# Six transformer layers on one chip: Wo and the first value's chunk of W1 split into high and low parts, floor on GpSimd, queues in a new order

### Which function is being tuned?

```python
for i in range(DEPTH):                                    # DEPTH = 6
    x = attn_layer(shift_tokens(x), Wqkv[i], q_scale[i], k_scale[i], Wo[i]) + x
    x = ffn_layer(shift_tokens(x), ln_g[i], ln_b[i], W1[i], b1[i], W2[i], b2[i]) + x

def attn_layer(x, Wqkv, qs, ksc, Wo):                     # 16 heads of 64
    q, k, v = split(x @ Wqkv)                             # 512 -> 3 x 1024
    q, k = l2norm(q) * qs, l2norm(k) * ksc                # l2norm: t / max(norm(t), 1e-12)
    q = q * cos * scale + rotate_half(q) * sin * scale
    k = k * cos / scale + rotate_half(k) * sin / scale
    return local_attention(q, k, v) @ Wo                  # causal softmax(8 q k^T) v; 1024 -> 512

def ffn_layer(x, g, bln, W1, b1, W2, b2):
    a, gate = split(layernorm(x, g, bln) @ W1 + b1)       # 512 -> 2 x 1365
    return a * gelu(gate) @ W2 + b2                       # 1365 -> 512
```

### What does the change do?

Chunks 6 and 7 (Wo) and 9 (the first value's chunk of W1) are split as well, so of a layer only chunk 8 and W2 stay unsplit (in the first layer k, q and v too). For this the mixed values are themselves kept as a high part (ScalarE, from the bank) and a low part (VectorE), in place of one copy. GpSimd takes the floor of the sums of squares, which VectorE took. The copies of the turned probabilities all go to ScalarE. The lists of all four engines are in a new order; steps can stand between any two pieces of a product. Ahead of the feed-forward 8 matmuls keep the clock where 12 did, and the first gate's bias row comes ahead of the turns of the normed rows. Which bank a turn uses, and which engine's semaphore tells that it is read, are now derived from the lists.

```diff
-ATTENTION_PE = (("product", "k0"), ("product", "q0"), ("product", "k1"), ("product", "q1", ("turn", 0)), ("scores", 0),
-    ("product", "v0"), ("turn", 1), ("product", "v1", ("turn_probs", 0), ("scores", 1)), ("values", 0), ("out", 0, 0),
-    ("turn_probs", 1), ("out", 0, 1, ("values", 1)), ("out", 1, 1), ("out", 1, 0))
-FFN_PE = (("gate", 0), ("value", 0), ("gate", 1), ("turn", 0), ("value", 1), ("gate", 2), ("turn", 1), ("value", 2),
-    ("out", 0), ("turn", 2), ("out", 1), ("out", 2))
-ATTENTION_TURNS = ("q0", "k0", "q1", "k1", "p0a", "p0b", "m0a", "m0b", "p1a", "p1b", "m1a", "m1b")
-ATTENTION_ACT = (("rows", 0), ("rows", 1), ("rows", 2), ("keys", 0), ("rows", 3), ("high", 0, 10, 0), ("high", 0, 10, 1),
-    ("exp", 0, 0), ("exp", 0, 1), ("values", 0), ("keys", 1), ("probs", 0), ("high", 0, 11, 0), ("exp", 1, 0), ("values", 1),
-    ("exp", 1, 1), ("high", 0, 11, 1), ("probs", 1), ("mix", 1, 0), ("high", 0, 12, 0), ("high", 0, 12, 1), ("high", 0, 13, 0),
-    ("high", 0, 13, 1))
-FFN_ACT = (("x_high",), ("high", 1, 0, 0), ("gelu", 0), ("high", 1, 0, 1), ("high", 1, 1, 0), ("high", 1, 1, 1), ("high", 1, 2, 0),
-    ("gelu", 1), ("high", 1, 2, 1), ("hidden", 0), ("high", 1, 3, 0), ("high", 1, 3, 1), ("gelu", 2), ("hidden", 1),
-    ("high", 1, 4, 0), ("high", 1, 4, 1), ("hidden", 2), ("high", 1, 5, 0), ("high", 1, 5, 1))
-ATTENTION_DVE = (("straight", 0), ("sums", 0), ("floor", 0), ("rotate", 0), ("straight", 1), ("sums", 1), ("floor", 1),
-    ("scale", 0), ("rotate", 1), ("straight", 2), ("sums", 2), ("floor", 2), ("queries", 0), ("rotate", 2),
-    ("straight", 3), ("sums", 3), ("floor", 3), ("max", 0, 0), ("negate", 0, 0), ("max", 0, 1), ("negate", 0, 1),
-    ("scale", 1), ("rotate", 3), ("invert", 0, 0), ("divide", 0, 0), ("queries", 1), ("invert", 0, 1), ("divide", 0, 1),
-    ("probs", 0), ("low", 0, 10, 0), ("max", 1, 0), ("negate", 1, 0), ("max", 1, 1), ("negate", 1, 1), ("mix", 0, 0),
-    ("mix", 0, 1), ("low", 0, 10, 1), ("invert", 1, 0), ("divide", 1, 0), ("invert", 1, 1), ("divide", 1, 1), ("probs", 1),
-    ("low", 0, 11, 0), ("mix", 1, 1), ("low", 0, 11, 1))
-FFN_DVE = (("x_low",), ("low", 0, 12, 0), ("low", 0, 12, 1), ("low", 0, 13, 0), ("low", 0, 13, 1), ("hidden", 0), ("low", 1, 0, 0),
-    ("low", 1, 0, 1), ("low", 1, 1, 0), ("low", 1, 1, 1), ("hidden", 1), ("low", 1, 2, 0), ("low", 1, 2, 1), ("hidden", 2),
-    ("low", 1, 3, 0), ("low", 1, 3, 1), ("low", 1, 4, 0), ("low", 1, 4, 1), ("low", 1, 5, 0), ("low", 1, 5, 1))
-ATTENTION_POOL = (("sines", 0), ("power", 0), ("sines", 1), ("power", 1), ("sines", 2), ("power", 2), ("sines", 3),
-    ("power", 3))
+ATTENTION_PE = (("turn_x", 1), ("product", "k0"), ("product", "q0"), ("product", "k1"), ("product", "q1", (1, "turn", "q", 0),
+    (3, "turn", "k", 0)), ("scores", 0), ("product", "v0"), ("product", "v1", (2, "turn", "q", 1), (2, "turn", "k", 1), (2,
+    "probs", 0, 0), (2, "scores", 1), (2, "probs", 0, 1)), ("values", 0, 0), ("values", 0, 1), ("out", 0, 0, (2, "probs", 1,
+    0)), ("probs", 1, 1), ("out", 0, 1, (3, "values", 1, 0), (3, "values", 1, 1)), ("out", 1, 1), ("out", 1, 0, (2, "shift")))
+FFN_PE = (("gate", 0), ("value", 0), ("gate", 1), ("value", 1), ("gate", 2, (1, "hidden", 0)), ("value", 2), ("down", 0, 0, (2,
+    "hidden", 1)), ("down", 0, 1), ("down", 1, 0, (1, "hidden", 2)), ("down", 1, 1), ("down", 2, 0), ("down", 2, 1), ("turn_x",
+    0))
+ATTENTION_ACT = (("high", 0, 6, 0), ("rows", 0), ("rows", 1), ("high", 0, 6, 1), ("rows", 2), ("high", 0, 7, 0), ("copy", "k0"),
+    ("rows", 3), ("exp", 0, 0), ("exp", 0, 1), ("copy", "k1"), ("copy", "p0a"), ("values", 0), ("copy", "p0b"), ("exp", 1, 0),
+    ("mix_high", 0, 0), ("exp", 1, 1), ("mix_high", 0, 1), ("values", 1), ("high", 0, 7, 1), ("copy", "p1a"), ("copy", "p1b"),
+    ("mix_high", 1, 0), ("mix_high", 1, 1), ("high", 0, 9, 0), ("high", 0, 9, 1), ("high", 0, 10, 0), ("high", 0, 10, 1),
+    ("high", 0, 11, 0))
+FFN_ACT = (("x_high",), ("high", 0, 11, 1), ("high", 0, 12, 0), ("high", 0, 12, 1), ("high", 0, 13, 0), ("high", 0, 13, 1),
+    ("gelu", 0), ("high", 1, 0, 0), ("high", 1, 0, 1), ("high", 1, 1, 0), ("high", 1, 1, 1), ("high", 1, 2, 0), ("high", 1, 2,
+    1), ("gelu", 1), ("hidden", 0), ("gelu", 2), ("high", 1, 3, 0), ("high", 1, 3, 1), ("hidden", 1), ("high", 1, 4, 0),
+    ("high", 1, 4, 1), ("high", 1, 5, 0), ("hidden", 2), ("high", 1, 5, 1))
+ATTENTION_DVE = (("straight", 0), ("sums", 0), ("rotate", 0), ("straight", 1), ("rotate", 1), ("sums", 1), ("scale", 0),
+    ("copy", "q0"), ("straight", 2), ("sums", 2), ("rotate", 2), ("straight", 3), ("max", 0, 0), ("max", 0, 1), ("negate", 0,
+    0), ("negate", 0, 1), ("low", 0, 6, 0), ("rotate", 3), ("invert", 0, 0), ("scale", 1), ("divide", 0, 0), ("sums", 3),
+    ("copy", "q1"), ("invert", 0, 1), ("divide", 0, 1), ("max", 1, 0), ("negate", 1, 0), ("low", 0, 6, 1), ("max", 1, 1),
+    ("negate", 1, 1), ("low", 0, 7, 0), ("invert", 1, 0), ("divide", 1, 0), ("mix_low", 0, 0), ("invert", 1, 1), ("mix_low", 0,
+    1), ("divide", 1, 1), ("low", 0, 7, 1), ("mix_low", 1, 0), ("mix_low", 1, 1))
+FFN_DVE = (("low", 0, 9, 0), ("x_low",), ("low", 0, 9, 1), ("low", 0, 10, 0), ("low", 0, 10, 1), ("low", 0, 11, 0), ("low", 0,
+    11, 1), ("low", 0, 12, 0), ("low", 0, 12, 1), ("hidden", 0), ("low", 0, 13, 0), ("low", 0, 13, 1), ("low", 1, 0, 0), ("low",
+    1, 0, 1), ("low", 1, 1, 0), ("hidden", 1), ("low", 1, 1, 1), ("hidden", 2), ("low", 1, 2, 0), ("low", 1, 2, 1), ("low", 1,
+    3, 0), ("low", 1, 3, 1), ("low", 1, 4, 0), ("low", 1, 4, 1), ("low", 1, 5, 0), ("low", 1, 5, 1))
+ATTENTION_POOL = (("sines", 0), ("floor", 0), ("sines", 1), ("power", 0), ("floor", 1), ("sines", 2), ("power", 1), ("floor",
+    2), ("sines", 3), ("power", 2), ("floor", 3), ("power", 3))
+LN_CLOCK = (8, 2, 2)
+
+def turns_of(steps):
+
+    names = {"turn_x": "x{}", "turn": "{}{}", "probs": "p{}{}", "values": "m{}{}", "hidden": "h{}"}
+    flat = [each for kind, *rest in steps for each in
+            [(kind, *(a for a in rest if type(a) is not tuple))] + [a[1:] for a in rest if type(a) is tuple]]
+    return [names[kind].format(*((a, "ab"[b[0]]) if kind in ("probs", "values") else (a, *b)))
+            for kind, a, *b in (s for s in flat if s[0] in names)]
+
 
...
-    TURNS = ["x0", "x1", *ATTENTION_TURNS, "n0", "n1", "h0", "h1", "h2"]
+    TURNS = ["x0", *turns_of(ATTENTION_PE), "n0", "n1", *turns_of(FFN_PE)[:-1]]
     turn_no = {n: i for i, n in enumerate(TURNS)}
     NT = len(TURNS)
 
-    TURN_DVE = [t for t in TURNS if t in ("x0", "x1", "q0", "q1", "p0b", "p1b", "m0a", "m0b", "m1b", "n1")]
-    TURN_ACT = [t for t in TURNS if t not in TURN_DVE]
+    MIXES = ["m0a", "m0b", "m1a", "m1b"]
+    copied_by = lambda steps: [s[1] if s[0] == "copy" else f"m{s[1]}{'ab'[s[2]]}" for s in steps if s[0] in ("copy", "mix_low")]
+    TURN_DVE = ["x0", "x1", *copied_by(ATTENTION_DVE), "n1"]
+    TURN_ACT = [*copied_by(ATTENTION_ACT), "n0", "h0", "h1", "h2"]
...
-    W1_SPLIT = (10, 11, 12, 13)
+    SPLIT_HERE, SPLIT_AHEAD = ({s[2] for s in ATTENTION_ACT + FFN_ACT if s[0] == "high" and s[1] == ahead} for ahead in (0, 1))
 
 
     def is_split(g):
 
-        return g % NCH in W1_SPLIT or g >= NCH and g % NCH < C_WO
+        return g % NCH in SPLIT_HERE or g >= NCH and g % NCH in SPLIT_AHEAD
...
+    mix_hi = nc.alloc_sbuf_tensor_at("mix_hi", [P, HALF, P], F32R, offset=nc.sbuf_base - 4 * HALF * P)
     turned_half = sb("turned_half", [P, 2, 512])
-
-    mixT = straight.rearrange("p s (h t) -> p (s h) t", h=4)
+    mix_lo = nc.alloc_sbuf_tensor_at("mix_lo", [P, HALF, P], F32R, offset=nc.sbuf_base - 4 * HALF * P)
...
+            def mixed_high(a, g):
                 ks = slice(4 * a + 2 * g, 4 * a + 2 * g + 2)
                 name = f"m{a}{'ab'[g]}"
-                turned_copy(l, name, mixT[:, ks], bank(name)[:, 0:256].rearrange("p (h t) -> p h t", h=2))
+                if (a, g) == (0, 0):
+                    act.wait_ge(cosines.sem, cosines.at(l, 4))
+                    act.wait_ge(sines.sem, sines.at(l, 4))
+                act.wait_ge(turned.sem, turned.at(l, turn_no[name] + 1))
+                nc.scalar.copy(mix_hi[:, ks], bank(name)[:, 0:256].rearrange("p (h t) -> p h t", h=2)).then_inc(mix_high.sem, 1)
...
+        def floor(l, r):
+
+            pool.wait_ge(sums_ready.sem, sums_ready.at(l, r + 1))
+            nc.gpsimd.tensor_scalar(ss[:, r], ss[:, r], 1e-24, None, ALU.max).then_inc(floored.sem, 1)
+
         def inverse_norms(l, r):
 
             pool.wait_ge(floored.sem, floored.at(l, r + 1))
             nc.gpsimd.tensor_tensor(rnorm[:, r], ss[:, r], minus_half[:], ALU.pow).then_inc(rnorm_ready.sem, 1)
 
         def layer(l):
-            run(ATTENTION_POOL, {"sines": lambda r: turned_part(l, r), "power": lambda r: inverse_norms(l, r)})
+            run(ATTENTION_POOL, {"sines": lambda r: turned_part(l, r), "floor": lambda r: floor(l, r),
+                                 "power": lambda r: inverse_norms(l, r)})
...
-            def floor(r):
-
```

(122 more changed lines are left out.)

54 lines of the change are left out of this document (24 added, 30 removed).

### What does the profiler show before the change?

One profiled execution on the slowest core, in us unless ns is written; L12 is line 12 of the kernel. 1 busy time (PEld: TensorE's weight loads), 2 busy tenths in 40 slices (PEclk: granted clock), 3 DMA queues, 4 the chain that ended last, 5 costly groups with the idle time before them and its releaser, 6 DMA issues.

```text
span 624.8 us, 9882 instructions; the slowest of 8 cores (616.9 to 624.8 us)
## 1 busy us (share of the span) xinstructions
PE 579.9 (93%) x3824; PEld 427.6 (68%) x3824; DVE 406.2 (65%) x616; ACT 300.2 (48%) x579; POOL 102.0 (16%) x104
## 2 busy tenths in 40 slices
PE   7887999998989999998999999999999989999997
PEld 4655668785754465876687775877668765876757
DVE  3487867565336666668665976848676786749641
ACT  3332246553202657438463675627574475536621
POOL 2220000000006300062000800035000710007010
PEclk9999999999999999999998999989998999989999
DMA  7801017025407975995489935996559954995000
GB/s 194 209 20 67 1 41 220 15 69 170 168 9 245 308 259 172 297 298 198 135 244 320 285 102 199 303 306 204 190 199 303 281 177 135 303 308 174 2 1 8
DMA packets 65849, 111.50 MB, mean 178 GB/s; under 512 B 6202, under 2 KB 18094, under 8 KB 65804
## 3 DMA queue, kind: packets, MB, share of 16 engines
q1 hardware_dynamic: 65804, 110.88, 57.0%
HBM read 110.74 MB, written 0.13 MB: 177 GB/s over the span
## 4 chain that ended last, share of the span: by engine, by line
PE 47%; DVE 11%; ACT 5%; issue 3%; SPq 2%; DMA 2%; DVEq 0%; ACTq 0%
PE proj L1590 17%; PE proj L1603 5%; PE proj L1610 5%; PE proj L1604 5%; PE score L1590 4%; ACT prob L1259 3%; PE proj L1578 2%; DMA chunk<-in_L_ffn_W_dram 2%; DVE rowmax L1441 2%; DVE qkv_rows L1404 2%; DVE ss L1420 2%; PE turnb L1699 1%; PE turnb L1782 1%; PE turnb L1712 1%; PE proj L1619 1%
## 5 line engine op out<-in xcount | busy, mean ns | idle before, releaser
L1478 DVE TENSOR_TENSOR ring_raw_as<-ring_raw,ring_hi 128x1024 fp32r<-128x1024 f32 (+1 forms) x64 | 69.3, 1129 | 1.2 <-ACT ring_hi L1281 1.2
L1351 POOL TENSOR_TENSOR turned_half<-straight,cur_tab 128x512 f32<-128x512 f32 x24 | 34.6, 1442 | 188.2 <-ACT straight L1243 188.1
L1281 ACT CAST ring_hi<-ring_raw 128x1024 fp32r<-128x1024 f32 (+1 forms) x64 | 59.3, 978 | 0.0
L1603 PE MATMUL proj<-ring_hi,x_hi 128*128 128x512 f32 x120 | 51.3, 428 | 2.3 <-ACT x_hi L1234 2.3
L1478 DVE TENSOR_TENSOR chunk_low<-chunk,ring_hi 128x1024 fp32r<-128x1024 f32 (+1 forms) x44 | 49.0, 1153 | 0.4 <-ACT ring_hi L1281 0.4
L1259 ACT ACTIVATE prob<-score,negmax,rnorm 128x128 f32<-128x128 f32 x96 | 42.7, 464 | 11.6 <-DVE negmax L1449 11.6
L1590 PE MATMUL proj<-ring_raw,xt 128*128 128x512 f32 x96 | 45.6, 620 | 2.0 <-DVE xt L1381 1.1
L1610 PE MATMUL proj<-ring_hi,x_lo 128*128 128x512 f32 x120 | 45.7, 402 | 0.0
L1359 POOL TENSOR_TENSOR rnorm<-ss,minus_half 128x8 f32<-128x8 f32 x24 | 43.3, 1804 | 2.6
L1281 ACT CAST ring_hi<-chunk 128x1024 fp32r<-128x1024 f32 (+1 forms) x44 | 41.9, 1000 | 3.0 <-DMA chunk<-in_L_ffn_W_dram 3.0
L527 DVE TENSOR_REDUCE partmax<-score_a 128x4 f32<-128x2048 f32 x16 | 36.6, 2289 | 8.1 <-PE score_a L738 8.1
(11 more groups left out here) (239 smaller groups left out, 1322.2 us busy)
## 6 DMA issues: line engine op xcount, KB each, us to landing
ring_raw<-in_L_ffn_Wqkv_dram SPq DMA_DIRECT2D x24, 1024.0 KB, 6.0
ring_raw<-in_L_ffn_W_dram SPq DMA_DIRECT2D x18, 1024.0 KB, 10.4
chunk<-in_L_ffn_W_dram SPq DMA_DIRECT2D x16, 1024.0 KB, 9.1
chunk<-in_L_ffn_Wqkv_dram SPq DMA_DIRECT2D x12, 1024.0 KB, 5.3
ring_raw<-in_L_ffn_Wo_dram SPq DMA_DIRECT2D x6, 1024.0 KB, 7.7
chunk<-in_L_ffn_Wo_dram SPq DMA_DIRECT2D x6, 1024.0 KB, 8.3
ring_raw<-in_L_ffn_W_dram SPq DMA_DIRECT2D x8, 684.0 KB, 7.3
chunk<-in_L_ffn_W_dram SPq DMA_DIRECT2D x4, 684.0 KB, 6.8
```

Source lines behind the costliest of these rows:

```text
L1281: nc.scalar.copy(high_slot(g)[at], raw[g % SLOTS][at]).then_inc(chunk_high.sem, 1)
L1351: nc.gpsimd.tensor_tensor(turned_half[:, r % 2].rearrange("p (h d) -> p h d", h=HALF), straight[:, r % 2].rearrange("p (h d) -> p h d", h= ...
L1478: nc.vector.tensor_tensor(low_part[g % SLOTS][at], raw[g % SLOTS][at], high_slot(g)[at].bitcast(F32), ALU.subtract).then_inc(chunk_low.sem, 1)
L1603: nc.tensor.matmul(dst, hi_lhs[:, t], hi[:, t, 0:n], start=first and t == 0, stop=False)
```

### How fast was the old version?

| | before |
|---|---|
| time, median of 3 runs | 638.64 us (636.63 to 651.15) |
| profiled execution: span of the slowest core | 624.8 us (cores 616.9 to 624.8) |
| PE busy | 579.9 us, 93% |
| DVE busy | 406.2 us, 65% |
| ACT busy | 300.2 us, 48% |
| POOL busy | 102.0 us, 16% |
| granted TensorE clock, die 0 / die 1 | 0.968 / 0.981 |

### What happened to the run time?

Faster: a run takes 3.8% less time than it did.

The changed kernel takes 614.74 us (median of 4 runs) against 637.65 us before: 22.9 us less, ratio 0.9615, 95% interval 0.9574 to 0.9657. It is faster by 3.9%, where 626 us and a range down to 617 us were forecast. The ratio compares only runs in which neither die lags behind the other at a lower clock; one of the four runs took 641.96 us, with cores granted down to 0.869.

A forecast was written before the change was run, and what follows sets the result against it. TensorE was taken to bound the layers; splits of 0.7 and 1.35 us and a bias row of 0.23 us made about 2.25 us a layer, 13 us over six. Likeliest 638.6 less 12.6, 626 us, between 617 and 636.

The forecast's parts named there:

- TensorE bounds the layers: All layers: TensorE is busy 60.91 of 64.00 us, so its matrix time counts for nearly its full length.
- The value's chunk of W1: Feed-forward: splitting the first value's 512-column chunk turns 3.44 us into 2.74 us, saving 0.7 us a layer.
- The four halves of Wo: Attention output: each 256-column half falls from about 1.7 to about 1.4 us; four save about 1.35 us a layer.
- the wait for the second heads' probabilities: Between Wo products: TensorE's wait for divided probabilities (0.42 and 0.57 us) lengthens by some 0.3 us.
- The bias row moved ahead: Start of the feed-forward: the first bias row goes ahead of the normed rows, saving 0.23 us a layer.
- The shorter warm run: Ahead of the feed-forward: fewer clock-keeping matmuls bring nothing, as the normalisation chain ends with the warm run.
- The order and the floor together: Forecast's text: longer probabilities wait against earlier scores and a hidden 1.05 us wait, put together at zero to 1 us gained.
- about 1 us of delay: GpSimd: a floor before each power of 1.64 us delays the keys' scale by about 1 us.
- the one wait of 1.05 us: TensorE, ahead of the second turn of heads: this wait gets half a v product to hide behind.
- The sum: Six layers at about 2.25 us each give 13 us; likeliest 638.6 less 12.6, 626 us.
- the splits' 2.05 us: Per layer: 0.7 us from the value's W1 chunk and about 1.35 us from the four Wo halves.
- VectorE and ScalarE have room for three more chunks: Beside the path: some 6 us more on ScalarE and 7 us on VectorE a layer fit, with less slack.

### Why the time fell by more than was forecast

The main cause: the new order of the queues and the floor's move to GpSimd took 2.00 us off each layer, where the forecast had put nothing into its sum. A layer runs from one matmul that shifts the rows to the next, over the gate's first product, the first W2 product, the scores and the value products of the first heads. It got shorter by 3.65 us, from 70.65 to 67.00 us at full granted clock, and the forecast had 2.25 us, all of it from splits and a bias row. The splits give 1.65 us (with them undone a layer takes 68.65 us). The other 2.00 us come from the new order and the floor on GpSimd, and nearly only together. With the floor put back on VectorE in the new order the layer rises to 68.93 us, by 1.93 us. With the floor alone moved in the old order it falls by 0.22 us only (70.43 us), with one turn alone moved by 0.11 us (70.54 us). Six times 3.65 us are 21.9 us, an estimate from layers behind the first one; the timed runs show 22.9 us (637.65 to 614.74 us).

How VectorE is held is shown by the kernel before at full clock. Three of the four floors in a layer on VectorE, 8 elements wide, and the multiplications by the sines on GpSimd beside them:

```profile
478.91 0.55 DVE L1426 TENSOR_SCALAR ss<-ss 128x8 f32<-128x8 f32 x1
...
481.63 1.12 DVE L1426 TENSOR_SCALAR ss<-ss 128x8 f32<-128x8 f32 x1
...
485.25 0.88 DVE L1426 TENSOR_SCALAR ss<-ss 128x8 f32<-128x8 f32 x1
```
```profile
477.63 1.80 POOL L1351 TENSOR_TENSOR turned_half<-straight,cur_tab 128x512 f32<-128x512 f32 x1 [35.41 <-ACT straight L1243]
...
481.44 1.28 POOL L1351 TENSOR_TENSOR turned_half<-straight,cur_tab 128x512 f32<-128x512 f32 x1
...
484.80 1.29 POOL L1351 TENSOR_TENSOR turned_half<-straight,cur_tab 128x512 f32<-128x512 f32 x1
```

The floors end at 479.46, 482.75 and 486.13 us, GpSimd's multiplications at 479.43, 482.72 and 486.09 us. So it is with all 24 floors of each of the eight cores: each ends 0.01 to 0.04 us after its neighbour's instruction. The four of this layer last 0.55, 1.12, 0.88 and 0.55 us, where a floor that met none of these took 0.17 us. That is 2.4 us more of VectorE's time, in the stretch in which TensorE waits for VectorE's rotated rows. The Trainium skill says in "SBUF — State Buffer", section "Who interferes with whom", that VectorE and GpSimd share one pair of ports; that a tensor_scalar on VectorE, which the floor is, can, under conditions on its operands, enter a mode that uses both pairs of ports, and a VectorE instruction with two SBUF inputs contends with GpSimd's reads; and of the two-port modes, that "Whoever issues first gets the shared pair for the whole instruction" while the other is fully blocked. By that rule each floor waits for the GpSimd instruction that was under way, and the trace agrees: in all four cases of this layer GpSimd had started first.

In the new order the same contest is over the keys' scale, a 128x512 multiplication on VectorE. Changed kernel (core 2), then the long layer of the kernel with the splits undone (core 5), VectorE and GpSimd in each:

```profile
489.69 0.69 DVE L1445 TENSOR_TENSOR qkv_rows<-qkv_rows,rnorm 128x512 f32<-128x512 f32 x1 [0.26 <-POOL rnorm L1387]
```
```profile
489.76 1.77 POOL L1374 TENSOR_TENSOR turned_half<-straight,cur_tab 128x512 f32<-128x512 f32 x1
```
```profile
473.97 1.54 DVE L1426 TENSOR_TENSOR qkv_rows<-qkv_rows,rnorm 128x512 f32<-128x512 f32 x1 [0.63 <-POOL rnorm L1368]
```
```profile
473.68 1.28 POOL L1355 TENSOR_TENSOR turned_half<-straight,cur_tab 128x512 f32<-128x512 f32 x1
```

In the changed kernel the scale starts 0.07 to 0.08 us ahead of GpSimd's sines, in the last five layers of all eight cores: it takes 0.69 us and the sines 1.75 to 1.77 us. With the floor put back on VectorE it starts 0.13 to 0.14 us behind them in the same layers, takes 1.70 to 1.72 us and the sines 1.29 to 1.30 us, and the layer is 1.93 us longer. In the kernel with the splits undone, whose floor stayed on GpSimd, one layer has the scale 0.29 us behind: it takes 1.54 us, TensorE waits 0.71 and 0.50 us for the scaled rows, and this layer has 70.40 us where its neighbours at full clock have 68.6 to 68.7 us. In the new order, then, which of the two engines starts first goes with 1.75 to 1.93 us of a layer, with a floor on VectorE or without. Why the scale comes later in that one layer was not settled.

Point by point:

- TensorE bounds the layers, so its matrix time counts in full: right. TensorE is busy 63.92 of 67.00 us after.
- The value's chunk of W1 saves 0.7 us: right. From its bias row to the next one it is 0.67 us less (3.67 to 3.00 us), and with the splits undone the stage is 0.65 us longer.
- The four halves of Wo save 1.35 us: too high, it was 0.98 us. The stage from the value products to the shift is 0.89 us longer without the splits, and the next one, into which the last Wo products reach, 0.09 us. Four pieces of an unsplit half take 1.72 us from start to start, twelve split products 0.12 us apart 1.44 us: 0.28 us saved by each half, so about 1.1 us, and behind each turn that stands between them the next product starts only after 0.19 to 0.22 us. The forecast foresaw that the wait for the second heads' probabilities grows, and it did (0.42 to 1.03 us), but this did not cost the splits their gain: with them undone TensorE idles 1.43 us in this stage, with them 1.38 us.
- The bias row moved ahead saves 0.23 us: wrong. It lay beside the normalisation. TensorE now waits 0.54 us for the normed columns (ScalarE, line 1319) where it waited 0.30 us, and from the turns of the normed rows to the gate's first product it takes 1.40 us before and after.
- The shorter warm run brings nothing: right; TensorE now waits 0.68 us in its place. It takes 0.85 us of busy time away (2.75 to 1.90 us) and nothing from the chain.
- The order and the floor together, "at zero to 1 us gained", with nothing of it in the sum: this is the step that failed. It was 2.00 us a layer, 12 us in all. 1.05 us of it lie between scores and values, where the wait of 1.05 us for the rotated rows is gone; 0.75 us from the gate to the scores, where waits of 0.46 and 0.41 us (for the layer's input and ahead of the first heads' turn) became one of 0.30 us; and 0.20 us around the shift (all three read between the kernel before and the changed one with the splits undone). The forecast took GpSimd's floor for about 1 us of delay (it takes 0.23 or 0.24 us in 18 of 24 cases on core 2) and VectorE's floors for small things, though the profile of the kernel before has 0.52 to 1.20 us on instructions of 8 elements; and it priced the one wait of 1.05 us alone, while the same chain stood behind the turn of the first heads too.
- The sum: six times 2.25 us are 13.5 us; the forecast wrote 13 and took 12.6 us off. Of the 2.25 us the splits' 2.05 us came out as 1.65 us and the bias row's 0.23 us as nothing; the 2.00 us of order and floor more than made up for both.
- VectorE and ScalarE have room for three more chunks (6 and 7 us a layer): right. ScalarE has 7.6 us more in a layer (40.79 to 48.40 us), VectorE only 2.9 us (51.51 to 54.40 us), since the floors and copies that it gave away stand against them. In a layer at full clock the trace names no weights' high or low part as what TensorE waited for (0.34 us ahead of Wo have no releaser in the profile).

The forecast took the profile of the kernel before as a picture of a layer. That layer was 72.4 us at a granted clock of 0.96, 1.75 us of it the clock's. This did not spoil the sum, which was one of differences, but the two profiled spans, 12.7 us apart, would have made it look right by luck.

One thing stays open. Undone one at a time in the new order, splits, floor and turn cost 1.65, 1.93 and 1.05 us, together more than 3.65 us. Floor and turn bear on the same chain, so that their parts overlap; this reading is argued from the waits, no run has both taken back. What the new order is worth by itself, in the unsplit kernel with the floors on VectorE, was not measured; if the splits' 1.65 us simply add, it is next to nothing (68.93 and 1.65 us are 70.58 us, against 70.65 us), an estimate.

### What carries over to other kernels?

An instruction of a few elements that lasts half a microsecond or more, here 0.52 to 1.20 us against 0.17 us, may be held: put its end beside the ends of the instructions on the other engines, as here on GpSimd, and move it there, or place it where that engine is idle. Where two engines hold each other, look at which starts first: here 0.2 us in the start of one instruction went with 1.9 us of a layer. A wait ahead of one step is often the visible end of a chain: moving that step alone moved the wait (0.11 us gained of 1.05 us), so an order must be changed for the whole chain, and one part of it measured alone says little of its worth inside. Where a program fills all eight cores, compare layers on cores at the same granted clock before comparing spans.

### What did the hardware show unexpectedly?

- TensorE's granted clock sits at 0.81 of full speed for long stretches: in the changed kernel's profile it is 0.81 from 184 to 352 us on core 5, after which it is whole for the rest; all eight cores had a mean of 0.943 to 0.950. It costs some 20 us of span: in one timed run of the changed kernel six cores at 0.939 to 0.945 spanned 611.5 to 613.4 us, two at 0.991 593.9 and 591.6 us. The Trainium skill describes in "TensorE: Matmul & The Clock Gate", section "Part 1: The HAM clock gate", a peak-current limiter that takes a die to 13/16 of its clock (0.8125). The level agrees with the trace. That it takes a whole die does not: in an execution of the kernel before, cores 0 and 1 had a mean of 0.943 and 0.950, cores 2 and 3 of the same die 0.992 and 0.997.
- What decides which cores get such a stretch, and how many, was not settled; the kernel before shows it as well.
- The engine that is held can be either: with the floors on VectorE in the new order the 128x512 scale behind a floor took 1.72 us instead of 0.69 us, while in the changed kernel GpSimd's sines take 1.77 us instead of 1.28 us. In the changed kernel VectorE is still held in one multiplication by the cosines (1.18 us against 0.69 us), 0.5 us a layer in place of 2.4 us.
